# A graph network's scatter: the window's column numbers are read from PSUM by the one-hot comparison

**Trace summary.** One profiled execution on the slowest core, in us unless ns is written; L12 is line 12 of the kernel. 1 busy time (PEld: TensorE's weight loads), 2 busy tenths in 40 slices (PEclk: granted clock), 3 DMA queues, 4 the chain that ended last, 5 costly groups with the idle time before them and its releaser, 6 DMA issues.

```text
span 2707.3 us, 51581 instructions
## 1 busy us (share of the span) xinstructions
PE 1908.5 (70%) x9382; PEld 1167.5 (43%) x9382; DVE 1953.2 (72%) x7955; ACT 1076.3 (40%) x2918; POOL 1617.7 (60%) x1611
## 2 busy tenths in 40 slices
PE   3566766766676667676667676677676677899998
PEld 1233333434343434323334343444343434677776
DVE  4677777777777777656777777777777775466665
ACT  1333333333333333343333333333333333576765
POOL 5377777777777777607777777777777770000000
PEclk7778677677777776796877867867768768899999
DMA  2555555555555555435555555555555552233331
GB/s 70 168 150 155 147 154 148 155 147 156 149 157 149 153 150 154 118 133 145 154 150 153 149 154 149 153 149 154 148 154 148 155 145 69 72 114 111 113 110 56
DMA packets 219454, 373.46 MB, mean 138 GB/s; under 512 B 71458, under 2 KB 139910, under 8 KB 216198
## 3 DMA queue, kind: packets, MB, share of 16 engines
q0 software_dynamic: 75264, 205.62, 27.3%
q1 hardware_dynamic: 144133, 167.17, 20.2%
HBM read 314.22 MB, written 58.39 MB: 138 GB/s over the span
## 4 chain that ended last, share of the span: by engine, by line
POOL 35%; issue 29%; PE 14%; DVE 9%; DMA 6%; ACT 3%; SPq 1%; DVEq 1%; POOLq 1%; ACTq 0%
POOL arena L556 35%; PE psum_main L1363 5%; PE scat L1388 4%; DMA arena<-A_tab,idx_st 3%; DMA idx_st<-in_idx 2%; DVE arena L917 2%; PE psum_main L1377 2%; DVE arena L957 1%; ACT arena L641 1%; PE psum_main L1212 1%; DVE junk L934 1%; DVE hot_d L956 1%; SPq L330 1%; DVE arena L1074 1%; POOLq L561 1%
## 5 line engine op out<-in xcount | busy, mean ns | idle before, releaser
L556 POOL DMA_INDIRECT arena<-A_tab,idx_st x1568 | 1560.4, 995 | 553.6 <-issue 461.4
L1239 PE MATMUL scat<-arena,oh 128*42 128x129 f32 x3136 | 671.6, 389 | 77.6 <-ACT arena L641 76.4
L1228 PE MATMUL psum_main<-bwin,oht 126*128 126x256 bf16 x1568 | 320.1, 313 | 573.8 <-DVE arena L917 505.9
L917 DVE TENSOR_TENSOR arena<-arena,psum_main 128x512 f32<-128x512 f32 x784 | 532.4, 679 | 224.8 <-DMA arena<-A_tab,idx_st 224.2
L1239 PEld LDWEIGHTS scat<-arena,oh 128*42 128x42 f32 x3136 | 494.5, 171 | 239.4 <-issue 202.5
L641 ACT ACTIVATE arena<-arena 128x128 f32<-128x128 f32 x1568 | 500.8, 391 | 36.2
L636 ACT ACTIVATE arena<-lg,attb 128x4 f32<-128x4 f32 x392 | 117.9, 301 | 881.4 <-DVE junk L934 881.4
L1228 PEld LDWEIGHTS psum_main<-bwin,oht 126*128 126x128 bf16 x1568 | 109.8, 104 | 729.8 <-DVE arena L917 641.2
L957 DVE TENSOR_SCALAR arena<-iota_c,keys 128x392 bf16<-128x392 bf16 x1176 | 399.4, 340 | 0.0
L934 DVE SCALAR_TENSOR_TENSOR junk<-arena,psum_main 128x128 bf16<-128x128 f32 x1568 | 380.7, 278 | 6.9
L1250 PE MATMUL psum_main<-arena,hot_d 128*128 128x392 bf16 x1176 | 307.6, 413 | 35.8 <-DVE arena L957 35.3
(11 more groups left out here) (204 smaller groups left out, 1699.2 us busy)
## 6 DMA issues: line engine op xcount, KB each, us to landing
rel_row<-rel_tab SPq DMA_DIRECT2D x196, 252.0 KB
arena<-C_tab SPq DMA_DIRECT2D x25, 1568.0 KB, 6.5
C_tab<-csb SPq DMA_DIRECT2D x196, 196.0 KB, 2.0
arena<-A_tab,idx_st POOLq DMA_INDIRECT x1568
bwin<-B_tab SPq DMA_DIRECT2D x588, 21.0 KB
B_tab<-arena SPq DMA_DIRECT2D x52, 192.0 KB, 1.9
A_tab<-arena SPq DMA_DIRECT2D x52, 128.0 KB, 1.7
idx_st<-in_idx SPq DMA_DIRECT2D x196, 4.0 KB
```

The source lines that it names most:

```text
L556: gp.indirect_dma_start(arow[:, u, t, :], None, A_tab, bass.IndirectOffsetOnAxis(ap=idx_st[:, u, t:t + 1], axis=0)).then_inc(gathered[u][t ...
L917: v_.tensor_tensor(pre[:, u, 2 * q:2 * q + 2, :], arow[:, u, 2 * q:2 * q + 2, :], bg[q], ALU.add).then_inc(added[u][q], 1)
L1228: ins = mm(bank[q][:, place:place + 2 * D], oht[:, u, t * P:(t + 1) * P], bwin[:, u, :], start=True, stop=True)
L1239: ins = mm(scat[u][0:WIN, 0:D + 1], oh[:, u, t, :], relu[:, u, t, :], start=(t == 0), stop=(t == TG - 1))
```

**Old kernel.**

| what | value |
|---|---|
| time, median of 3 runs | 2712.27 us (2710.47 to 2717.95) |
| the profiled execution | 2709.17 us, span 2707.3 us |
| PE busy | 1908.5 us (70% of the span) |
| DVE busy | 1953.2 us (72%) |
| ACT busy | 1076.3 us (40%) |
| POOL busy | 1617.7 us (60%) |
| chain that ended last | POOL 35%, issue 29%, PE 14%, DVE 9%, DMA 6% |
| line 556 on POOL, the gathers | 1560.4 us, 1568 instructions |
| line 927 on DVE, the scatter's one-hot | 196 instructions |

**Task.**

```python
h = x
for _ in range(2):
    edge_feat = concatenate([h[src], h[dst]], axis=-1)
    messages = relu(edge_feat @ msg_W1 + msg_b1) @ msg_W2 + msg_b2
    att = sigmoid(relu(edge_feat @ att_W1 + att_b1) @ att_W2 + att_b2)
    aggregated = segment_sum(messages * att, dst, num_segments=3125)
    new_h = relu(concatenate([h, aggregated], -1) @ upd_W1 + upd_b1) @ upd_W2 + upd_b2
    h = new_h + h + global_repr
x = layernorm(x + h)
# then q, k, v from x; softmax of q[dst] . k[src] over the edges of each dst,
# the weighted sum of v[src], a last linear layer, relu, and
x = layernorm(x + ...)
```

**Patch.**

`iota_w`, a tile of SBUF that holds the numbers 0 to 41 on every partition, is copied into the last 42 columns of a PSUM bank at the start of each pass over the groups, beside the copy of the attention weights that is already made there. The comparison that builds the scatter's one-hot then reads the numbers from PSUM instead of from SBUF. Its other operand (`dst_rel`, in SBUF), its output and its size stay as they are.

```diff
         attw_ps = bank[4][:, 0:D]
+        iota_w_ps = bank[4][:, 512 - WIN:512]
         count_ps = bank[5][:, 0:LO]
...
                 def scatter_hot(g, u):
-                    v_.tensor_tensor(oh[:, u, :, :], iota_w[:, :].unsqueeze(1).to_broadcast([P, TG, WIN]),
+                    v_.tensor_tensor(oh[:, u, :, :], iota_w_ps.unsqueeze(1).to_broadcast([P, TG, WIN]),
                                      dst_rel[:, bass.ds(g * TG, TG)].unsqueeze(2).to_broadcast([P, TG, WIN]),
                                      ALU.is_equal).then_inc(oh_ready[u], 1)
...
                 v_.tensor_copy(attw_ps, attw[:, :])
+                v_.tensor_copy(iota_w_ps, iota_w[:, :])
                 v.wait_ge(base_ready, p + 1)
```

**Effect.** The edit saved 1.4% of the run time.

The changed kernel takes 2675.95 us (median, 2672.59 to 2683.17) against 2713.61 us for the kernel before in the same comparison. The ratio is 0.9863, with a 95% interval of 0.9841 to 0.9885: it is faster by 1.4%, or 38 us. The profiled executions, 2709.17 us before and 2677.59 us after, are 31.6 us apart.

What follows compares the result with a forecast made beforehand. The prediction took GpSimd, writing the row gathers' descriptors, to bound message passing. Removing 0.18 us in each of 196 groups gives 35 us, less a few groups, about 33 us: 2679 us, range 2671 to 2694 us.

Steps and rivals of the forecast that it cites:

- GpSimd sets the pace of the groups: Message passing: GpSimd's gathers, 0.95 us plus a 0.30 us gap, eight per group, bound the kernel; VectorE has slack.
- The stretch comes from two SBUF operands on VectorE: Gather starting under the scatter's one-hot comparison: 1.13 us, 0.18 us over its neighbours; no stretch with one operand in PSUM.
- The size: Over 196 groups: one gather's 0.18 us stretch goes, 35 us, less a few groups per layer's start, about 33 us.
- The comparison stays as long as it was: Scatter's one-hot comparison on VectorE: with one operand in PSUM it should stay close to its 0.49 us.
- The other stretches stay: Gathers not under the comparison: their stretches remain, such as the 1.08 us gather before it.
- The chance on the other side: Scatter's comparison gets longer with PSUM, GpSimd still held: could add 0.02 us per group, 2716 us; chance of slower 0.02.

**Why the prediction was right.**

The main cause of the gain is that the gathers of GpSimd which begin while VectorE builds the scatter's one-hot are no longer held up. Before, 158 gathers began 0.14 to 0.25 us after the comparison had begun, and took 1.127 us in the mean. After, 76 gathers began in the same place against it, and took 0.948 us, the time of an undisturbed gather. The comparison lasted 0.49 us both times. Over the trace the gathers' delay under this operation fell from 29.2 us to nothing.

- **GpSimd sets the pace of the groups and never waits beyond its gap of 0.30 us.** This held within each layer; the one longer gap between two gathers, 84.6 us, lies between the layers. With the comparison made twice from PSUM, VectorE was busy for 76 us longer and the kernel took 2673.55 us, no longer than the changed kernel's 2675.95.
- **The stretch comes from two SBUF operands on VectorE.** This held, and it was read from two kinds of row alone: the comparison with two SBUF inputs over a gather of 1.13 us, and the addition with one PSUM input over a gather of 0.94 us. The second row was no evidence: that addition began 0.40 us after its gather, and in the kernel of 2682.59 us, whose comparison is moved one step later in VectorE's order with both inputs in SBUF, gathers under which it began 0.10 to 0.45 us after their start took 0.948 us too. So this half of the reading was right by luck as far as that row goes. The trace of before had rows that do bear on it: 229 gathers began 0.02 to 0.10 us after a logit operation, which reads its weights from PSUM, and took 0.946 us, the operation 0.276 us. With the weights in SBUF, 210 such gathers took 0.977 us and the operation 0.334 us. Two rows of before, with the gather 0.12 us behind the operation's start:

```profile
1045.84 0.29 DVE L934 SCALAR_TENSOR_TENSOR junk<-arena,psum_main 128x128 bf16<-128x128 f32 x1
...
1045.96 0.95 POOL L556 DMA_INDIRECT arena<-A_tab,idx_st  x1 [0.30 <-issue]
```

Two runs settled the rest. With the other operand of the comparison in PSUM, and the row of 42 numbers in SBUF, the 89 gathers that began at the same place took 0.947 us. With the attention weights of the logit operations put back into SBUF, and the comparison left in PSUM, the whole gain went: 2710.64 against 2710.26 us before the change. The Trainium skill says the same in "SBUF — State Buffer", section "Who interferes with whom": a VectorE instruction with two SBUF inputs contends with a GpSimd instruction that reads SBUF, as its second input comes through the read interface that they share. The trace agrees, with 1.127 and 0.948 us. The page adds, marked as inferred, that descriptor generation needs the write interface, so that a tensor_tensor leaves it alone. For these indirect gathers the measurement decides otherwise; that they are held up at the reading of their indices is my reading, and no run separated it.
- **Two SBUF inputs aren't the only form that does it.** The pick's one-hot has one tensor input in SBUF and a column of scalars, in bf16, and the gather under it took 1.08 us before and after the change. The count one-hots, of the same form, cost another 23.0 us before. "SBUF — State Buffer" of the Trainium skill, in the same section, counts tensor_scalar among the operations that can run in a mode with both ports and then contend. The 1.08 us agrees; no run here changed that operation.
- **The size: 0.18 us for nearly every one of 196 groups, about 33 us.** The trace has 164 such gathers and 29.2 us, some 4 us less than forecast, since in 32 groups the comparison fell elsewhere. The profiled executions are 31.6 us apart, the medians 38 us, with an interval of about 6 us either way, so the forecast 2679 us lies 3 us from the measured 2676. The 6 us between 31.6 and 38 are explained by no row; 13 later runs of the kernel before had a median of 2710.26 us, which makes the gain 34 us.
- **The comparison stays as long as it was.** It went from 494 to 498 ns. The Trainium skill states in "VectorE: DVE Perf Modes", section "Why PSUM operands drop a tier", that a PSUM operand holds fp32 to one element per cycle. The two medians agree with it: this operation had no faster mode to lose.
- **The other stretches stay.** This step was wrong in detail. With the shorter groups VectorE's other operations fall elsewhere against the gathers: the delays under the pick's one-hot halved (21.0 to 10.5 us), those under the count one-hots and the addition behind them rose from 23.7 to 31.9 us. The two nearly cancel, so the sum came out right by luck in this part. 3.9 us of the 31.9 are 41 gathers that began 0.15 us after an addition right behind a count one-hot, whose row had ended 0.07 us before; they took 1.044 us. Six at the same place behind an addition that followed a logit operation took no more than 0.95 us, so the addition isn't what holds them. Why a one-hot that has ended still does stays open.
- **The chance on the other side**, a longer comparison that holds GpSimd all the same, had no support: no gather under the PSUM comparison took over 0.96 us.

**What to carry to other kernels.**

Where GpSimd's indirect transfers set the pace, compare the mean of its gathers with their median: here 995 against 948 ns, and the difference times the count was 74 us. That sum is an upper bound: 29 us of it belonged to the operation that was changed, 44 us to one-hots with one tensor input in SBUF, which no run here treated. Then look in the timeline at what VectorE runs when a stretched one begins. An operation with two SBUF inputs is the one to treat, either with one input in PSUM, or by a place in VectorE's order where it begins inside a gather and not before one. One step later gave 2682.59 us here with no memory used. Work added to VectorE with a PSUM operand cost nothing as long as it waited for the gathers anyway.

**What the runs showed of the hardware.**

- **A gather is held only if the operation has begun before it.** With both inputs in SBUF and the comparison placed 0.10 to 0.45 us after the start of 184 gathers, these took 0.948 us in the mean, and the comparison's median went from 494 to 504 ns. The delay of a gather that does begin under such an operation was the operation's end minus the gather's start minus 0.13 us: 0.49 us from 1041.84 and a gather from 1042.03 give 0.17, and the gather took 1.13 in place of 0.95. Over the 158 gathers that began 0.14 to 0.25 us after the comparison, this misses by 2 ns in the mean. It doesn't cover the gathers held to 1.044 us behind a count one-hot.
- **At nearly the same moment VectorE loses.** With the logit operations' weights in SBUF, 222 operations began between 0.04 us before a gather and 0.02 us after it. They took 0.340 us in the mean, where 0.28 is usual, and all but 19 of the gathers kept their 0.95 us. The gather loses where the operation is further ahead: of 41 gathers that it preceded by 0.045 to 0.105 us the mean was 1.034 us, and the operations took 0.285. The section "Who interferes with whom" of the Trainium skill has it that issue order decides who waits. The comparison before and inside a gather agrees with it. The logit operations agree only if the moments that decide may lie some 0.04 us off the rows' starts, since one that began 0.03 us ahead of its gather still waited; no row shows those moments. The page also has the holder keep the ports for the whole instruction. The comparison that started 0.34 us into a gather took 0.50 us, so the gather didn't keep it waiting to its end.
- **Two operations back to back go ahead of a waiting gather.** A gather held by the pick's one-hot took 1.08 us when an operation with a PSUM input followed, and 1.28 us when one with two SBUF inputs was queued behind. With the weights in SBUF this befell 146 of the 148 gathers that began under the pick's one-hot, some 30 us at 0.20 us each, the larger part of what that run lost.
- **Small shifts count.** A copy of 8 columns that VectorE made ahead of the pick's one-hot put that 0.07 us later, the gather under it took 1.14 us in place of 1.08, and such gathers were 100 instead of 81. The kernel took 2683.16 us with a comparison as harmless as the changed kernel's; the 9 us more under the pick's one-hot are of the size of the 7 us by which it fell short.
